# Graph layer with a mixture of experts on one core: gated expert rows added to the output by scatters inside the node loop, instead of a combination of nodes at the end

## The chip, the core and the metric

One core of a Trainium2 chip runs the whole kernel. The metric is the device time of one execution in microseconds, median of several. The engines are named as in the profile: PE (matmul), DVE (vector), ACT (scalar), POOL (GpSimd, which here issues all indirect DMAs), SP (which issues the plain DMAs). "SPq" rows are DMA issues of SP.

## What is computed

6250 nodes of 256 features, 106250 edges, eight experts, two of them for each node:

```
xn = layernorm(x)
neighbor = segment_sum(edge_weight * xn[src], dst)               # gather by edge
g = leaky(xn @ W1.T + b1 + (neighbor + neighbor * xn) @ W2.T + b2);  g = g / |g|
m = layernorm(linear attention of xn) * gamma
x2 = x + g + m
z = layernorm(layernorm(x2));  top-2 of softmax(z' @ Wr + br)    # z' = layernorm(x2)
out = x2 + sum over the node's two experts of  w_e * (gelu(ln_e(z) @ W1_e + b1_e) @ W2_e + b2_e)
```

What matters here is the last line. The rows of an expert are worked on in tiles of 256 rows, and each node's output is its x2 row and two gated rows that come out of two different tiles.

## The kernel before

**Loops.** After the tables of normalised rows and the attention sums are made, one loop runs over 49 tiles of 128 nodes ("node n"). Node n also does part of the edge work: its iteration i = n + 5 gathers 16 x 128 rows of `xn16_table` with 16 indirect DMAs on POOL (`gathers`, two halves h = 0 and 1 of eight, into `got0` and `got1`), and PE multiplies them into windows of the accumulator (`edges(i, 0..3)`: the first two use half 0, the last two half 1). DVE's `adds(i, h)` frees a half and writes the indices of the next (`idx`, L1162), which is what POOL waits for (`s_idx`). Edge iterations end with node 46.

From node 8 on, the router's rows of each node are scattered into `slots` by expert (`scatters`, two indirect DMAs, L703, between the two quarters of POOL's half 0), and full tiles of 256 such rows are worked on inside the same loop: node n carries the up product of tile j = n - 9 and the down product of tile j - 1. 41 tiles are done so (NSEL), and 15 more after the last node (NPOST; "post tiles"), 56 in all (PAIRS), which include padding.

**Order within one node, on each engine.** All engines run an order that is written out by hand; semaphores tie them.
- PE (`node` at L1939): `edges` 0 and 1; `tile_T(j)` (transposes, L1878); `x2_transposed(m)` of the node before; `node_in`; `logits(m)`, which waits for ACT's copy `x2T` (L944); the up products with the node's products between them; `node_mix`; `edges` 2 and 3; `tile_down(j - 1)`.
- ACT (`node` at L894) ends a node with `high_h`, `gated(j - 1)` (L890, the tile's rows times their gates, into `yg`) and the copy `x2T`.
- DVE (`node` at L1483): `adds(i, 0)`, `split_x`, router, front, softmax, leaky, `node_back`, `adds(i, 1)`, the low halves of h (L1402) and `tile_y` (L1421).
- POOL: half 0 of the gathers with the scatters in its middle, then half 1.
- SP: node loads and stores, `tile_w1`, `tile_rows`, `tile_w2` and `y_store`.

**What becomes of a gated tile.** The first 37 tiles (NKEEP) are stored by SP to `y_table` (`y_store`, L510). ACT's `gated(j)` waits until tile j - 1 is stored (`s_ys`), since `yg` is one buffer. The other 19 (NLATE) stay in SBUF (`late`). Then the combination: DVE computes for all nodes where in `y_table` their rows lie (`limits`, `locate`, L1451 to L1469, nine batches), POOL gathers two rows for each node (`combine`, L722), SP reloads the node's output tile (`comb_load`, L548), DVE adds (`comb_add`, L1476 and L1478) and SP stores it again (`comb_store`, L554), for all 49 node tiles, six buffers deep. This starts in node 46 and lies beside nodes 47 and 48 and the post tiles. When all of these stores have landed, POOL adds the 19 late tiles to the output in DRAM, two indirect accumulating scatters for a tile (L748), each pair waiting until the pair before has landed:

```
for k in range(NLATE):
    pool.wait_ge(s_yg, NKEEP + k + 2)
    if k:
        pool.wait_ge(s_add, AD0 + 32 * k)
    for a in range(2):
        pool.indirect_dma_start(out=out[:, :], out_offset=...toki[:, k, a:a + 1]..., in_=late[k][:, a, :], compute_op=ALU.add)
```

Of the kernel before, what the change touches and what calls it, by code (L numbers as in the profile page):

```python
# [13 lines left out]
P = 128  # L14
# [40 lines left out]
YZ = NKEEP * 2 * P  # L55
FAR = 1048576.0
LB = 12
BATCHES = -(-2 * NT // LB)
COMBS = ((1, 3), (2, 3), (3, 2))
NB = 6  # L60


def program(nc, x, src, dst, edge_weight, gnn_W1, gnn_b1, gnn_W2, gnn_b2, Wqkv, Wout, gamma,
# [29 lines left out]
def whole(nc, part, xn_table, xn16_table, slots, ytab, wtab1, wtab2, x, src, dst, edge_weight, gnn_W1, gnn_b1,  # L93
# [15 lines left out]
    def cut(at, n, dt=F32):  # L109
# [128 lines left out]
    toki = dabT[:, 320:320 + 2 * NLATE].bitcast(I32).rearrange("p (s k) -> p s k", k=2)  # L238
    idxc = dabT[:, 360:360 + 2 * NT].bitcast(I32)
    slotall = dabT[:, 460:460 + 2 * NT]  # L240
    shift = wallT[:, 0:2 * NKEEP].rearrange("p (k s) -> p k s", k=2)
    placed = wallT[:, 100:100 + 2 * NT]
    limit = dabT[:, 720:720 + 2 * NKEEP].rearrange("p (k s) -> p k s", k=2)
    g64 = dabT[:, 560:576].rearrange("p (c e) -> p c e", c=KC)
    bT = dabT[:, 576:592].rearrange("p (c e) -> p c e", c=KC)
    cur = sb("cur", [P, NEXP])
# [16 lines left out]
    located = wkv[:, :, :, :].rearrange("p a c n -> p (a c n)").bitcast(F32)  # L263
    comb = [acc_flat[:, 9216 + b * 3 * D:9216 + (b + 1) * 3 * D].rearrange("p (k d) -> p k d", k=3) for b in range(4)]
    comb += [view[:, 0:3 * D].rearrange("p (k d) -> p k d", k=3)
             for view in (srcT[:, :], wT[:, :, :].rearrange("p k t -> p (k t)").bitcast(F32))]
# [111 lines left out]
    s_ys = sem("s_ystored")  # L378
# [3 lines left out]
    s_list, s_pads, s_lc, s_place = sem("s_list"), sem("s_pads"), sem("s_lc"), sem("s_place")  # L382
    s_cg, s_cxl, s_cst = s_got[0][0:NB], s_x[0:NB], s_cl + s_tab[1:3]
    CG0, CX0, CS0 = 16 * EIT, 16, [16 * -(-(NT - b) // XB) for b in range(XB)] + [32 * 4] * 2
    s_cd = sem("s_comb_done")
    s_add, AD0 = s_got[1][NB], 16 * EIT

# [10 lines left out]
    def _(sp):  # L398
# [37 lines left out]
        for k in range(2):  # L436
            sp.dma_start(ytab[YZ + k * P:YZ + (k + 1) * P, :], zeros[:, 0:D]).then_inc(s_ys, 16)
        sp.dma_start(out[N:N + 2 * P, :].rearrange("(a p) d -> p a d", p=P), zeros[:, 0:D].unsqueeze(1).to_broadcast([P, 2, D])).then_inc(s_out, 16)
# [68 lines left out]
        def y_store(j):  # L507

            sp.wait_ge(s_yg, j + 2)
            sp.dma_start(ytab[bass.ds(j * 2 * P, 2 * P), :].rearrange("(a p) d -> p a d", p=P), yg).then_inc(s_ys, 16)  # L510

# [9 lines left out]
        def node(n, s=None, j=None, e=None, combs=(0, 0)):  # L521
# [8 lines left out]
            comb_io(combs[0])  # L530
# [1516 lines left out]
```

## Time and profile before

| | us |
|---|---|
| median of 3 runs | 1884.93 (1880.22 to 1885.21) |
| the profiled execution | 1885.66, its span 1883.5 |
| busy in the span | PE 1455.2, DVE 1305.6, POOL 1152.1, ACT 809.5 |
| chain that ended last, by engine | PE 34%, DMA 18%, DVE 18%, issue 14%, POOL 6%, ACT 5% |

How to read it: every time is counted from the first instruction of one profiled execution. The busy share is an average over stages: in the last two of the page's 40 slices (47 us each) PE is busy 1 tenth and 0, and DMA 3 tenths at 39 GB/s. In the node loop POOL is at 6 to 7 tenths of busy time, but each of its indirect DMAs is followed by 0.30 us that count as idle ("issue"), so that its real occupation is higher than its busy share. "PEclk" is TensorE's granted clock in tenths of its full 2.4 GHz. In the profile's timeline a row has its start, its duration, the engine, the line, what it writes from what, and in brackets the engine's idle time before it and what ended that.

### The profile page before, as it was taken

How to read it: one execution, taken by the hardware profiler on the slowest of the kernel's cores; microseconds unless marked ns; L12 is line 12 of the kernel's file. 1: busy time of each engine (PE TensorE's matmuls, PEld its weight loads, DVE VectorE, ACT ScalarE, POOL GpSimd, SP SyncE). 2: the span in 40 equal slices, each digit the busy share in tenths (PEclk: the TensorE clock that was granted, in tenths of full speed). 3: DMA queues.
4: the chain of work that ended last, by engine and by line, in shares of the span. 5: the costliest groups of instructions: out<-in, count | busy, mean ns of one | idle time of the engine just before them, and what ended most of it. 6: DMA issues, size and time to landing. Idle time of an engine off the chain costs nothing.

```text
span 1883.5 us, 43760 instructions
## 1 busy us (share of the span) xinstructions
PE 1455.2 (77%) x13365; PEld 1204.6 (64%) x13365; DVE 1305.6 (69%) x4205; ACT 809.5 (43%) x1694; POOL 1152.1 (61%) x1101
## 2 busy tenths in 40 slices
PE   2449967877788988999889898988898675766910
PEld 1227746766577777777777787777777554655810
DVE  6965557777778888888888878888878875553400
ACT  1424423343355555555545555555555443433500
POOL 0436677777777777777777776777776433650344
PEclk9769967576778898888888988888888787887965
DMA  6654438778667777676776676677666657997833
GB/s 211 211 175 141 143 104 274 248 242 270 211 196 220 225 217 221 207 217 206 225 225 213 213 216 210 217 226 219 212 211 206 198 163 254 310 254 201 239 39 39
DMA packets 186776, 387.44 MB, mean 206 GB/s; under 512 B 28572, under 2 KB 135086, under 8 KB 170334
## 3 DMA queue, kind: packets, MB, share of 16 engines
q1 hardware_dynamic: 127292, 243.71, 40.4%
q0 software_dynamic: 55680, 140.18, 26.4%
q10 hardware_dynamic: 3746, 2.83, 0.5%
q8 instruction: 30, 0.49, 0.1%
q14 instruction: 28, 0.23, 0.0%
HBM read 313.62 MB, written 72.98 MB: 205 GB/s over the span
## 4 chain that ended last, share of the span: by engine, by line
PE 34%; DMA 18%; DVE 18%; issue 14%; POOL 6%; ACT 5%; SPq 2%; DVEq 2%; ACTq 0%; POOLq 0%
PE bank L1634 32%; DMA stage<-in_L_ffn_W_dram 5%; POOL got L692 4%; DMA out_dram<-acc 3%; DMA out_dram<-got,dabT 2%; DMA stage<-w_table 2%; POOL out_dram L748 2%; DMA out_dram<-arena,dabT 2%; PE bank L1878 1%; DMA got<-xn_table,idx 1%; DMA arena<-slots 1%; DVE arena L1421 1%; ACT arena L864 1%; ACT arena L874 1%; DVE st L1045 1%
## 5 line engine op out<-in xcount | busy, mean ns | idle before, releaser
L692 POOL DMA_INDIRECT got<-xn_table,idx x832 | 857.7, 1031 | 367.8 <-issue 231.0
L1634 PE MATMUL bank<-arena,stage 128*128 128x256 f16 x1968 | 286.3, 304 | 5.0 <-issue 5.0
L1634 PEld LDWEIGHTS bank<-arena,stage 128*128 128x128 f16 x1968 | 217.8, 112 | 64.7 <-issue 16.9
L1634 PE MATMUL bank<-hot,got 128*128 128x64 f16 x4992 | 190.8, 198 | 62.3 <-DMA got<-xn_table,idx 55.2
L1634 PEld LDWEIGHTS bank<-hot,got 128*128 128x128 f16 x4992 | 178.0, 102 | 81.1 <-DMA got<-xn_table,idx 66.3
L1634 PE MATMUL bank<-stage,arena 128*128 128x256 f16 x1968 | 223.1, 274 | 5.3 <-DMA stage<-w_table 5.3
L1634 PEld LDWEIGHTS bank<-stage,arena 128*128 128x128 f16 x1968 | 190.7, 98 | 28.0 <-issue 5.6
L864 ACT ACTIVATE arena<-bank,dabT 128x256 f32<-128x256 f32 x328 | 133.5, 473 | 55.9 <-PE bank L1634 55.0
L1176 DVE TENSOR_TENSOR hot<-mask,wT 128x512 f16<-128x512 f16 x210 | 144.4, 692 | 1.0
L722 POOL DMA_INDIRECT acc<-y_table,dabT x66 | 69.0, 1046 | 107.2 <-DVE acc L1478 74.2
L703 POOL DMA_INDIRECT slots<-row,slot x98 | 101.7, 1038 | 40.3 <-issue 28.9
L924 ACT ACTIVATE sd<-mv,eps 128x1 f32<-128x1 f32 (+1 forms) x147 | 42.5, 289 | 181.1 <-DVE mv L1303 129.1
L1402 DVE TENSOR_TENSOR arena<-arena 128x512 f16<-128x512 f32 x164 | 107.2, 694 | 0.0
L1878 PE MATMUL bank<-ident,arena 128*128 128x128 f32 x224 | 46.1, 342 | 76.8 <-DVE arena L1421 39.5
L1634 PE MATMUL bank<-wqkv,nT 128*128 128x256 f32 (+1 forms) x196 | 97.9, 652 | 0.5 <-ACT nT L899 0.5
L874 ACT ACTIVATE arena<-arena 128x512 f16<-128x512 f32 x164 | 92.9, 613 | 3.2 <-PE bank L1634 1.7
L1878 PEld LDWEIGHTS bank<-ident,arena 128*128 128x128 f32 x224 | 30.7, 171 | 82.3 <-DMA arena<-slots 41.7
L1394 DVE CAST acc<-bank 128x512 f16<-128x512 f32 x15 | 10.4, 692 | 104.8 <-PE bank L1878 89.4
L981 ACT ACTIVATE acc<-bank,dabT 128x256 f32<-128x256 f32 x120 | 49.9, 467 | 75.5 <-PE bank L1634 75.4
L1191 DVE TENSOR_TENSOR acc<-acc,bank 128x128 f32 x208 | 59.5, 286 | 23.1 <-issue 4.7
L1171 DVE TENSOR_TENSOR mask<-iota,dstT 128x512 f16<-128x512 f16 x105 | 72.3, 689 | 2.5
L1634 PE MATMUL bank<-wkv,xT 128*128 128x512 f16 (+1 forms) x294 | 73.1, 386 | 0.3 <-ACT xT L823 0.3
(305 smaller groups left out, 3045.9 us busy)
## 6 DMA issues: line engine op xcount, KB each, us to landing
stage<-w_table SPq DMA_DIRECT2D x96, 1024.0 KB, 6.7
stage<-in_L_ffn_W_dram SPq DMA_DIRECT2D x16, 1024.0 KB, 11.5
w_table<-arena SPq DMA_DIRECT2D x16, 1024.0 KB
arena<-w_table SPq DMA_DIRECT2D x16, 1024.0 KB, 6.9
arena<-slots SPq DMA_DIRECT2D x56, 260.0 KB, 8.9
got<-xn_table,idx POOLq DMA_INDIRECT x832, 3.2
y_table<-xin SPq DMA_DIRECT2D x37, 256.0 KB, 5.3
arena<-in_L_ffn_b_dram SPq DMA_DIRECT2D x56, 128.0 KB, 7.0
```

The source lines that it names most:

```text
L692: pool.indirect_dma_start(out=got[h][:, k, :], out_offset=None, in_=xn16_table[:, :], in_offset=bass.IndirectOffsetOnAxis(ap=idx[h][:, k:k ...
L703: pool.indirect_dma_start(out=slots[:, :], out_offset=bass.IndirectOffsetOnAxis(ap=slot[0:rows, k:k + 1], axis=0), in_=row[0:rows, :], in_ ...
L722: pool.indirect_dma_start(out=comb[b][0:rows, k, :], out_offset=None, in_=ytab[:, :], in_offset=bass.IndirectOffsetOnAxis(ap=idxc[0:rows, ...
L864: last = act.activation(h32[:, 2 * q + c, :], banks[6 + q % 2][:, c * 2 * P:(c + 1) * 2 * P], ACT.Gelu, bias=b1[:, bass.ds(e8[0] + (2 * q ...
L874: act.activation(hhl[:, 0, 2 * q:2 * q + 2, :], h32[:, 2 * q:2 * q + 2, :], ACT.Copy).then_inc(s_hh, 1)
L981: last = act.activation(h32p[:, h, 2 * q + c, :], banks[1 + q][:, c * 2 * P:(c + 1) * 2 * P], ACT.Gelu, bias=b1[:, bass.ds(e8[0] + (2 * q ...
L1171: dve.tensor_tensor(mask[h][:, :, :], iota16[:, :].unsqueeze(1).to_broadcast(shape), dstT[:, t].unsqueeze(2).to_broadcast(shape), ALU.is_e ...
L1176: ins = dve.tensor_tensor(hot[h][:, k - 1, :, :], mask[h][:, :, :], wT[:, k - 1, t].unsqueeze(2).to_broadcast(shape), ALU.mult)
L1191: dve.tensor_tensor(view, view, psE[h][:, g * KC * W:(g + 1) * KC * W].rearrange("p (c w) -> p c w", c=KC), ALU.add).then_inc(s_acc, 1)
L1402: last = dve.tensor_tensor(split[:, 1, two_, :], wide[:, two_, :], split[:, 0, two_, :], ALU.subtract)
L1634: return pe.matmul(o, lhsT, rhs, start=start, stop=stop, **kw)
L1878: last = pe.transpose(bank[:, (2 * c + a) * P:(2 * c + a + 1) * P], xe[:, h, a, c * P:(c + 1) * P], ident[:, :])
```

## The change

No combination any more. `y_table`, `limits`, `locate`, `combine`, `comb_add`, `comb_load`, `comb_store` and `y_store` are gone, and every one of the 56 tiles is added to the output by two accumulating scatters (`tile_out` on POOL), in the order of the tiles, each waiting for the landing of the one before. 35 of them are issued inside the loop, in iterations i = 17 (TLAG) to 51, of tile i - 17, between POOL's half 0 and half 1; two more stand after the loop, before the scatters of nodes 45 and 46, and 19 behind the scatters of node 48. The token numbers that address them (`toki`) are now kept for each tile by `tile_gates` (one more small DVE instruction in each node) and copied at the node's end to a fixed place (`tokens_next`). `gated(j)` on ACT waits for the landing of tile j - 1's adds in place of its store. The loops end one node later, since nodes 46 to 48 have no parts of the combination. The rows of `out` behind the nodes, which take what padding rows add, are cleared by two DMAs, one of SP and one of POOL.

```diff
@@ sync
-        for k in range(2):
-            sp.dma_start(ytab[YZ + k * P:YZ + (k + 1) * P, :], zeros[:, 0:D]).then_inc(s_ys, 16)
...
-                if not_first(j) and not (isinstance(j, int) and j > NKEEP):
-                    y_store(j - 1)
-            comb_io(combs[1])
@@ gpsimd
+        def tile_out(j, source, tok=None):
+
+            pool.wait_ge(s_yg, j + 2)
+            if tok is None:
+                tok = toki[:, j, :]
+            else:
+                pool.wait_ge(s_tok, j + 1)
+            pool.wait_ge(s_out, 16 * j + 16 * SEL0 + 16 if not (isinstance(j, int) and j >= NSEL) else 16 * NT + 16)
+            pool.wait_ge(s_add, 32 * j + 16)
+            pool.sem_inc(s_hold, 1)
+            for a in range(2):
+                pool.indirect_dma_start(out=out[:, :], in_=source[:, a, :], in_offset=None, compute_op=ALU.add,
+                                        out_offset=bass.IndirectOffsetOnAxis(ap=tok[:, a:a + 1], axis=0)
+                                        ).then_inc(s_add, 16)
...
-        with pool.Fori(CTX_IT + 3, EIT) as i:
+        with pool.Fori(CTX_IT + 3, TLAG) as i:
             gathers(i, 0, lambda: scatters(i - (CTX_IT + 3)))
             gathers(i, 1)
...
+        with pool.Fori(TLAG, EIT) as i:
+            gathers(i, 0, lambda: scatters(i - (CTX_IT + 3)))
+            tile_out(i - TLAG, yg, tokn)
+            gathers(i, 1)
+        for m in range(EIT - CTX_IT - 3, NT):
+            if m - (EIT - CTX_IT - 3) + EIT - TLAG < NKEEP:
+                tile_out(m - (EIT - CTX_IT - 3) + EIT - TLAG, yg)
+            scatters(m)
+        for j in range(NKEEP, PAIRS):
+            tile_out(j, late[j - NKEEP])
@@ scalar, gated(j)
-                act.wait_ge(s_ys, 32 + 16 * j)
+                act.wait_ge(s_add, 32 * j + 16)
@@ vector
+            dve.tensor_scalar(toki[:, bass.ds(j, 1), :].rearrange("p a b -> p (a b)"), xe[:, h, :, D], 0.0, None, op0=ALU.add)
...
+        def tokens_next(j):
+
+            dve.wait_ge(s_add, 32 * j + 16)
+            dve.tensor_copy(tokn[:, :], toki[:, bass.ds(j, 1), :].rearrange("p a b -> p (a b)")).then_inc(s_tok, 1)
...
-            if batch is not None:
-                locate(batch)
-                comb_add(combs[0])
...
+                if i is not None and not_first(j):
+                    tokens_next(j - 1)
```

POOL's loop before, from its first quarter of half 0 to its end (`got<-xn_table,idx` are the gathers, `slots<-row,slot` the scatters of a node's router rows):

```order
L692 DMA got<-xn_table,idx 128x512 [waits s_idx]
L692 DMA got<-xn_table,idx 128x512 x3
L700 REGISTER_ALU
L703 DMA slots<-row,slot 52480x260 [waits s_slot]
L703 DMA slots<-row,slot 52480x260
L692 DMA got<-xn_table,idx 128x512 x4
L689 REGISTER_ALU
L692 DMA got<-xn_table,idx 128x512 [waits s_idx]
L692 DMA got<-xn_table,idx 128x512 x7
L711 REGISTER_ALU
```

And the same place now (`out_dram<-xin,dabT` are the accumulating scatters out of `yg`):

```order
L630 DMA got<-xn_table,idx 128x512 x4
L651 REGISTER_ALU
L655 REGISTER_ALU [waits s_tile_yg]
L656 ISA [waits s_tokens_next]
L657 ISA [waits s_out]
L660 DMA out_dram<-xin,dabT 6506x256 [waits s_added]
L660 DMA out_dram<-xin,dabT 6506x256
L627 REGISTER_ALU
L630 DMA got<-xn_table,idx 128x512 [waits s_idx]
L630 DMA got<-xn_table,idx 128x512 x7
```

Two indirect DMAs with four waits stand between the last gather of half 0 and the first of half 1; all else on POOL's loop is in its old place.

ACT at the end of a node in the loop, before (`xin<-arena,dabT` is `gated`, `x2T<-bank` the copy that PE's logits wait for):

```order
L874 ACTIVATE arena<-arena 128x512 [waits s_tile_gelu]
L888 ISA [waits s_tile_gates,s_tile_y1]
L890 ISA [waits s_ystored]
L890 ACTIVATE xin<-arena,dabT 128x256
L890 ISA
L890 ACTIVATE xin<-arena,dabT 128x256
L944 ACTIVATE x2T<-bank 128x256 [waits s_x2T]
```

And now:

```order
L803 ACTIVATE arena<-arena 128x512 [waits s_tile_gelu]
L817 ISA [waits s_tile_gates,s_tile_y1]
L819 ISA [waits s_added]
L819 ACTIVATE xin<-arena,dabT 128x256
L819 ISA
L819 ACTIVATE xin<-arena,dabT 128x256
L873 ACTIVATE x2T<-bank 128x256 [waits s_x2T]
```

No instruction moved here; the semaphore that counted the stores of tiles now counts the landings of their adds, and the copy to `x2T` stands behind that wait as it did before.

## Rows read from the trace of the kernel before

**Rows 1.** Busy time by stage: stage, length, busy (instructions), granted clock, DMA share, GB/s
```profile
547.60:1440.00 892.40, 807.67 (x8015) 686.37 (x8015) 724.41 (x2591) 468.74 (x1015) 639.86 (x631) 0.87 0.70 216
...
1466.30:1498.00 31.70, 21.01 (x134) 17.21 (x135) 28.93 (x86) 14.47 (x31) 16.46 (x16) 0.77 0.58 189
1498.00:1526.20 28.20, 20.67 (x133) 17.03 (x134) 23.14 (x80) 13.51 (x29) 12.28 (x13) 0.80 0.70 219
...
1571.50:1797.40 225.90, 179.93 (x1500) 153.42 (x1500) 100.78 (x235) 97.48 (x208) 83.43 (x74) 0.89 0.83 243
1798.10:1883.50 85.40, 0.00 (x0) 0.00 (x0) 0.00 (x0) 0.89 (x2) 39.15 (x26) 0.51 0.36 40
```

**Rows 2.** Waits of POOL, 600 to 1500 us: sum, times, longest
```profile
POOL got L692 <- DVE idx L1162: 66.9, 33, 3.1
```

**Rows 3.** Timeline of POOL in one node of the loop
```profile
1004.60 1.40 POOL L692 DMA_INDIRECT got<-xn_table,idx  x1 [2.43 <-DVE idx L1162]
...
1020.96 1.00 POOL L703 DMA_INDIRECT slots<-row,slot  x1 [0.30 <-issue]
...
1027.39 0.95 POOL L692 DMA_INDIRECT got<-xn_table,idx  x1 [0.30 <-issue]
1030.20 1.40 POOL L692 DMA_INDIRECT got<-xn_table,idx  x1 [1.85 <-DVE idx L1162]
```

**Rows 4.** Timeline of ACT at the end of a node
```profile
1006.62 0.91 ACT L890 ACTIVATE xin<-arena,dabT 128x256 f32<-128x256 f32 x2 [1.61 <-DVE arena L1421]
1007.43 0.36 ACT L944 ACTIVATE x2T<-bank 128x256 f32<-128x256 f32 x1
```

**Rows 5.** Timeline of PE: logits, last gathers used, next transposes
```profile
1007.85 0.66 PE L1634 MATMUL bank<-wr,x2T 128*128 128x8 f32 x4 [0.26 <-ACT x2T L944]
...
1030.70 0.35 PE L1634 MATMUL bank<-hot,got 128*128 128x64 f16 x6 [0.19 <-DMA got<-xn_table,idx]
1032.11 1.08 PE L1878 MATMUL bank<-ident,arena 128*128 128x128 f32 x4 [1.05 <-DVE arena L1421]
```

**Rows 6.** Timeline of DVE: back part of a node, next indices
```profile
1021.67 0.43 DVE L1275 BATCH_NORM_STATS2 bn<-bank 128x6 f32<-128x256 f32 x1 [1.84 <-PE bank L1634]
...
1029.21 0.17 DVE L1162 TENSOR_SCALAR idx<-srcT 128x8 int32 x1
```

**Rows 7.** Timeline of SP's DMA issues: the loop's weight loads
```profile
1020.91 0.34 SPq L471 DMA_DIRECT2D stage<-w_table  x1
...
1030.15 0.34 SPq L483 DMA_DIRECT2D stage<-w_table  x1
```

**Rows 8.** DMA issues in the loop: times, KB, median us to landing
```profile
stage<-w_table SPq DMA_DIRECT2D x66, 1024.0 KB, 6.8
```

**Rows 9.** Timeline of POOL: accumulating scatters, beside and after the last post tiles
```profile
1751.51 1.55 POOL L748 DMA_INDIRECT out_dram<-got,dabT  x1 [5.78 <-DMA out_dram<-got,dabT]
...
1771.98 1.55 POOL L748 DMA_INDIRECT out_dram<-got,dabT  x1 [7.85 <-DMA out_dram<-got,dabT]
...
1782.47 1.55 POOL L748 DMA_INDIRECT out_dram<-got,dabT  x1 [7.09 <-DMA out_dram<-got,dabT]
...
1790.55 1.55 POOL L748 DMA_INDIRECT out_dram<-got,dabT  x1 [4.67 <-DMA out_dram<-got,dabT]
...
1873.37 1.55 POOL L748 DMA_INDIRECT out_dram<-hot,dabT  x1 [2.96 <-DMA out_dram<-hot,dabT]
1875.22 1.55 POOL L748 DMA_INDIRECT out_dram<-hot,dabT  x1 [0.30 <-issue]
```

**Rows 10.** Timeline of PE: up products of post tiles 3, 10, 13, 14
```profile
1597.28 4.09 PE L1634 MATMUL bank<-acc,arena 128*128 128x256 f16 x36
...
1722.67 6.91 PE L1634 MATMUL bank<-acc,stage 128*128 128x256 f16 x36 [12.78 <-DMA stage<-w_table]
...
1759.60 4.09 PE L1634 MATMUL bank<-acc,arena 128*128 128x256 f16 x36
...
1770.52 4.09 PE L1634 MATMUL bank<-acc,stage 128*128 128x256 f16 x36
```

**Rows 11.** Timeline of DVE: the list of post tiles is ready
```profile
1539.70 0.18 DVE L1580 CAST dabT<-dabT 128x30 int32<-128x30 f32 x1
```

**Rows 12.** Timeline of SP's DMA issues between the last node and the post tiles
```profile
1543.45 0.34 SPq L489 DMA_DIRECT2D arena<-in_L_ffn_b_dram  x1
...
1554.32 11.13 SPq L598 DMA_DIRECT2D slots<-padrow  x8
```

More of the change, by code:

```diff
@@ L381, in whole @@
     s_Y, s_y1, s_yg, s_gt, s_gc = (sem(f"s_tile_{n}") for n in ("Y", "y1", "yg", "gates", "gc"))
[L382 to L386, printed above, removed]
+    s_list, s_pads, s_lc = sem("s_list"), sem("s_pads"), sem("s_lc")
     def not_first(j):
@@ L582, in _ @@
         node(SEL0 + 1, s=1, j=0)
-        with sp.Fori(SEL0 + 2, FULL - 2) as n:
+        with sp.Fori(SEL0 + 2, FULL - 1) as n:
             node(n, s=n - SEL0, j=n - (SEL0 + 1))
-        n = FULL - 2
-        node(n, s=n - SEL0, j=n - SEL0 - 1)
-        for t in range(NB - 1):
-            comb_load(t)
-        node(FULL - 1, s=NSEL - 2, j=NSEL - 3, combs=COMBS[0])
-        node(FULL, s=NSEL - 1, j=NSEL - 2, combs=COMBS[1])
+        for n in range(FULL - 1, NT):
+            node(n, s=n - SEL0, j=n - SEL0 - 1)
         tile_w2(NSEL - 1)
-        comb_io(COMBS[2][0])
         sp.wait_ge(s_list, 1)
@@ L750, in _ @@
-        pool.wait_ge(s_add, AD0 + 32 * NLATE)
     @block.scalar
@@ L956, in _ @@
         node(SEL0 + 1, SEL0, j=0)
-        with act.Fori(SEL0 + 2, FULL - 2) as n:
+        with act.Fori(SEL0 + 2, FULL - 1) as n:
             node(n, n - 1, j=n - (SEL0 + 1))
-        for n in range(FULL - 2, NT):
+        for n in range(FULL - 1, NT):
             node(n, n - 1, j=n - SEL0 - 1)
@@ L1291, in node_back @@
             if j is not None:
-                tile_gates(j, 0, j - NKEEP if isinstance(j, int) and j >= NKEEP else None)
+                tile_gates(j)
             fill(i, 0, (2,))
@@ L1542, in _ @@
         node(SEL0 + CTX_IT + 2, SEL0 + 1, SEL0, s=1, j=0)
-        with dve.Fori(SEL0 + 2, FULL - 2) as n:
+        with dve.Fori(SEL0 + 2, FULL - 1) as n:
             node(n + (CTX_IT + 1), n, n - 1, s=n - SEL0, j=n - (SEL0 + 1))
-        n = FULL - 2
-        limits()
-        node(EIT - 1, n, n - 1, s=n - SEL0, j=n - SEL0 - 1)
-        locate(0)
-        locate(1)
-        node(None, FULL - 1, FULL - 2, s=NSEL - 2, j=NSEL - 3, batch=2, combs=COMBS[0])
-        node(None, FULL, FULL - 1, s=NSEL - 1, j=NSEL - 2, batch=3, combs=COMBS[1])
+        for n in range(FULL - 1, NT):
+            node(None, n, n - 1, s=n - SEL0, j=n - SEL0 - 1)
         j = NSEL - 1
@@ L1589, in _ @@
             low_h(j, q, h32, hhl)
-        locate(4)
-        comb_add(COMBS[2][0])
         tile_y(j, 0, j + 1, banks[5])
-        for b in range(5, BATCHES):
-            locate(b)
-        comb_add(COMBS[2][1])
         def loads(s):
@@ L1976, in _ @@
         node(SEL0 + CTX_IT + 2, SEL0 + 1, SEL0, j=0)
-        with pe.Fori(SEL0 + 2, FULL - 2) as n:
+        with pe.Fori(SEL0 + 2, FULL - 1) as n:
             node(n + (CTX_IT + 1), n, n - 1, j=n - (SEL0 + 1))
-        for n in range(FULL - 2, NT):
-            node(EIT - 1 if n == FULL - 2 else None, n, n - 1, j=n - SEL0 - 1)
+        for n in range(FULL - 1, NT):
+            node(None, n, n - 1, j=n - SEL0 - 1)
         j = NSEL - 1
```

140 lines of the change are left out of this document (17 added, 123 removed).

## The prediction

> **What bounds the kernel now.** I read the busy time by stage first, because the change takes work out of the end and puts work into the loop. Its last stage is 85.4 us without PE or DVE: only POOL's 38 accumulating scatters [rows 1]. Before it 225.9 us pass over the 15 post tiles, PE busy 180 of them, DMA at 0.83. The node loop has 892.40 us for 35 nodes, 25.50 us each, and is bound by a ring of PE and DVE: from PE's logits (1007.85) its products and DVE's back part run to the next indices at 1029.21, and on to the transposes of the next node at 1032.11 [rows 5, 6]. So each stage has its own limit, and the page's shares say little.
>
> Next I read POOL in the loop. Per node it has 18 indirect DMAs: 639.86 us over 35 nodes is 18.28 us of busy time, and 18 gaps of 0.30 us make 23.7 us of the 25.5 [rows 1, 3]. What is left is the wait for half 1's indices, 66.9 us in 33 times, 2.0 us each [rows 2]. That is POOL's whole reserve. Last, PE takes the last gather of half 0 at 1030.70 and only 1 us later starts the transposes [rows 5]: there is little reserve behind POOL either.
>
> **The end.** Before, DVE's last tile result is ready at 1798.10 and the span ends 85.4 us later [rows 1]. Now the adds run along with the tiles. A pair of scatters costs 1.55 + 0.30 + 1.55 of issue, and 2.96 us after the second one's end the next pair starts where nothing else runs: 6.4 us [rows 9]. Beside the post tiles' weight loads it was 3.4 + 4.67 to 3.4 + 7.85, that is 8.1 to 11.3, mean 9.8 over the four rows. Post tiles come every 10.9 us at best (below), so POOL keeps up, but the last two tiles come closely, since there is no up product after the 15th: I give the last pair 1.8 us of waiting for the one before, 6.4 for itself, and 3.8 us from the last landing to the end of the span (1875.22 + 1.55 + 2.96 = 1879.7, against 1883.5). That is 12.0 us in place of 85.4: **-73.4**. Ends: 10 and 22 us (a backlog of one slow pair), so -75 to -63.
>
> **The post tiles.** From the 3rd up product to the 14th are 1770.52 - 1597.28 = 173.2 us for 11 tiles, 15.7 each; in the last of them, when the combination's traffic is over, they follow after 10.9 us [rows 10]. In between PE waits for weights, 12.78 us before the 10th [rows 10]. The combination's loads, stores and gathers go, 4 x 128 KB for each node tile, and the adds stay, which ran beside the 10.9 us tiles as well. I take 11.2 us a tile: 11 x 4.5 = **-50**. Bounds: -53 at 10.9; -25 if weights set a rate of 13.5.
>
> **Between the last node and the post tiles.** The list of post tiles is ready at 1539.9 [rows 11], SP's last necessary issue before it is at 1543.45, but the pad stores start at 1554.32, behind combination stores that wait for DVE's nine batches and adds [rows 12]. Without them they start at about 1545.3, and the row load of the first post tile waits for them: **-9** (bounds 0 and -11).
>
> **Nodes 47 and 48** carry DVE's batches and adds and take 31.7 and 28.2 us [rows 1]. They have no edge work and should not need more than a loop node's 25.5: 6.2 + 2.7 = **-9** (bounds -3 and -14). DVE's `locate` work in the later stage hides behind nothing else and is in the 9 us above. The two cleared blocks of `y_table` at the start are worth about 1 us, and one small DVE instruction more in each node about the same the other way: nothing.
>
> **The loop, first limit: POOL.** Two scatters of 1.55 us with 0.30 each are 3.7 us more in each of 35 nodes [rows 9]. 23.7 + 3.7 = 27.4 us, against 25.5. The reserve of 2.0 hides half of it. If POOL alone binds, that is +1.9 us x 35 = +66. Queued behind the adds are half 1's gathers and, through them, the next half 0, which PE needs first in its node.
>
> **The loop, second limit: a ring through the adds' landing.** `gated` of the next tile now waits on ACT until the pair has landed. It stands at the end of ACT's node, at 1006.62 in these rows, and POOL's pair would start only at about 1002.5, when the last gather of half 0 is out (1004.60 less the idle 2.43 us, and 0.3) [rows 3]. Before, the store that ACT waited for was a node old; now the landing is some us late. Behind `gated` on ACT is the copy to `x2T`, and PE's logits wait for that (1006.62 to 1007.85, 1.2 us) [rows 4, 5]. So the ring goes: logits, 22.35 us to the first gather of half 1 (1030.20) [rows 3, 5]; 18 DMAs with 17 gaps, 18.28 + 5.1 = 23.4 us; 0.3; the pair's landing L; 1.3 to the logits, which are those of two nodes later. Node time = (47.35 + L) / 2. With L = 6.4 it is 26.9, less than POOL's 27.4; with 8.1, 27.7; with 9.8, 28.6; with 11.3, 29.3. DVE's new copy at the node's end waits for the same landing, which costs nothing more: it has 2.2 us of work before it needs the logits' result, and POOL needs its indices only after half 1's eight gathers.
>
> Which L? The first weight load of the node (1020.91) has landed by 1027.7, at a median of 6.8 us, and the second is issued at 1030.15 [rows 7, 8]. The pair would start about 18 us after the logits, near 1026 on the clock of these rows, so its first half falls into the end of one load, its landing into the start of the next. I take the mildest of the pairs that ran beside weights, 8.1 us: node time 27.7, +2.2 us x 35 = **+77**. Bounds: +60 (POOL's reserve turns out 0.2 us larger) and +133 (L = 11.3).
>
> Two rules of the Trainium skill speak on L. In the trace a pair beside weights takes 1.7 to 4.9 us longer to land than a lone one [rows 9]. "DMA: Bandwidth & Descriptors", Queues, rings and completion order, has each DMA engine serve the queue rows in turn by packets, so that a pair issued among megabyte loads shares the engines with them; by that rule the trace agrees, and the sum would go to the upper end, +98 or more. The same page, Anatomy of one DMA, fits a DMA's time as about 2.0 us and its bytes at 436 GB/s; for 128 KB that is an estimate of 2.3 us, so L would be 5.7, the second ring would never bind and the sum would be +66. The trace's lone pair is slower than that, 2.96 us after the issue's end.
>
> **Sum.** 1885.66 - 73.4 - 50 - 9 - 9 + 77 = 1821.3 in the profiled execution's terms. That execution stands 0.7 us above the median of the runs, so 1821.
>
> **The rivals.**
> A. The forecast, L about 8: 1821, its own range 1806 to 1838. Chance 0.50.
> B. Only POOL binds: L at 7.4 or less. For it: the gap between the two weight loads and the 2.96 us of lone pairs. Against it: DMA share 0.70 in the loop. Node time 27.4, 1885.7 - 141.4 + 66 = 1810, 1800 with the upper bounds of the gains. Chance 0.15.
> C. The pair lands as slowly as amid the post tiles, L = 9.8 to 11.3: node time 28.6 to 29.3, +108 to +133, 1852 to 1877. For it: both megabyte loads are issued within 10 us around the pair [rows 7]. Against it: the post stage's share is 0.83, the loop's 0.70 [rows 1]. Chance 0.17.
> D. Slower than before: the ring through ACT costs more than the end gives. The gains are 141.4 us, 4.04 a node; the node time would have to pass 29.5, so L 11.7 us. There also DVE's indices for half 0 come too late for POOL (from 12 us on), which lengthens the ring further. At L = 13 it is 30.2 us a node, +164, 1908. For it: an accumulate reads the output's row before it writes, and no row shows one beside random gathers; against it: the longest pair seen is 11.3. Chance 0.08.
> E. The post tiles don't quicken beyond 13.5 us a tile, because weights of 2 MB each set their rate: 1846. Against it: tiles that follow after 10.9 us with adds beside them [rows 9, 10]. Chance 0.08.
> The remaining 0.02 is no change.
>
> **How the numbers follow.** A, B, C and E are faster: 0.90. Within 0.3% (5.7 us, about what a measurement of this kernel tells from no change): 0.02, the upper edge of C. Slower: 0.08, D. The range 1800 to 1868 takes in A, B, E and two thirds of C.
>
> **What would show it.** The first step is right if POOL no longer waits for `idx` before half 1, and the second if ACT's `gated` waits for DMA landings on `out_dram` in each node, PE's logits for ACT's `x2T`, and the node takes 27.4 to 28.3 us; a node time of 27.4 with no such wait is B. L is read from the start of a node's first add to `gated`. After the last node PE's up products should follow each other in about 11 us with hardly a wait for weights, and the span should end about 12 us after DVE's last `tile_y`. The prediction fails if the loop's nodes pass 29.5 us or if the post tiles stay above 14 us.

## The result: 0.8% faster, where 3.4% was forecast

The changed kernel takes 1867.76 us (median of four runs, 1866.76 to 1869.27), the kernel before beside it 1883.55 us; the ratio is 0.992, 95% interval 0.990 to 0.994. The forecast was 1821. Its profiled execution has a span of 1867.5 us, and by that one span the gain is 16.0 us, made of two large parts: the node loop lost 129.2 us and everything behind it won 145.0 (the remaining 0.2 lies ahead of the loop).

| stretch, from PE's transposes of one node or tile to another's | before | after | difference | forecast |
|---|---|---|---|---|
| 35 nodes of the loop | 893.2 | 1022.4 | +129.2 | +77 |
| nodes 47 and 48 | 60.0 | 47.5 | -12.5 | -9 |
| last node to the first post tile | 45.2 | 38.1 | -7.1 | -9 |
| post tiles up to the third up product | 25.8 | 23.6 | -2.2 | 0 |
| up products of post tiles 3 to 14 | 173.2 | 120.1 | -53.1 | -50 |
| up product 14 to DVE's last result | 27.5 | 27.5 | 0 | 0 |
| DVE's last result to the end | 85.4 | 15.3 | -70.1 | -73.4 |

### The profile page after: what moved, and what is told of

Its sections match the earlier page's. It is cut to its first block and busy times, and to the rows that moved or that the text cites. A ratio compares the mean times of both kernels' runs of the same rounds, so it can differ in the third digit from the quotient of the medians.

```text
span 1867.5 us, 43728 instructions
## 1 busy us (share of the span) xinstructions
PE 1445.0 (77%) x13365; PEld 1208.3 (65%) x13365; DVE 1244.5 (67%) x4130; ACT 804.7 (43%) x1694; POOL 1169.4 (63%) x1078
## 5 line engine op out<-in xcount | busy, mean ns | idle before, releaser
L630 POOL DMA_INDIRECT got<-xn_table,idx x832 | 854.1, 1027 | 334.5 <-issue 234.9
L1512 PE MATMUL bank<-hot,got 128*128 128x64 f16 x4992 | 185.7, 198 | 43.6 <-DMA got<-xn_table,idx 38.1
L1512 PEld LDWEIGHTS bank<-stage,arena 128*128 128x128 f16 x1968 | 190.9, 98 | 29.9 <-issue 7.2
L641 POOL DMA_INDIRECT slots<-row,slot x98 | 103.3, 1054 | 102.2 <-DVEq L1295 78.8
L660 POOL DMA_INDIRECT out_dram<-xin,dabT x76 | 123.8, 1629 | 44.3 <-issue 22.2
L1512 PE MATMUL bank<-wr,x2T 128*128 128x8 f32 (+1 forms) x196 | 46.9, 349 | 121.3 <-ACT x2T L873 120.1
L1512 PEld LDWEIGHTS bank<-wr,x2T 128*128 128x128 f32 (+1 forms) x196 | 42.2, 301 | 138.0 <-ACT x2T L873 138.0
L819 ACT ACTIVATE xin<-arena,dabT 128x256 f32<-128x256 f32 x76 | 34.5, 500 | 183.9 <-DMA out_dram<-xin,dabT 149.4
L1346 DVE COPY dabT<-dabT 128x2 int32 x37 | 9.0, 242 | 103.5 <-DMA out_dram<-xin,dabT 103.5
```

Source lines behind the costliest of these rows:

```text
L630: pool.indirect_dma_start(out=got[h][:, k, :], out_offset=None, in_=xn16_table[:, :], in_offset=bass.IndirectOffsetOnAxis(ap=idx[h][:, k:k ...
L641: pool.indirect_dma_start(out=slots[:, :], out_offset=bass.IndirectOffsetOnAxis(ap=slot[0:rows, k:k + 1], axis=0), in_=row[0:rows, :], in_ ...
L660: pool.indirect_dma_start(out=out[:, :], in_=source[:, a, :], in_offset=None, compute_op=ALU.add, out_offset=bass.IndirectOffsetOnAxis(ap= ...
L819: last = act.activation(dst_[:, a, :], y[:, a, :], ACT.Copy, scale=gates[:, bass.ds(j, 1), a:a + 1].rearrange("p a b -> p (a b)"))
L1512: return pe.matmul(o, lhsT, rhs, start=start, stop=stop, **kw)
```

## The profile after

Busy time by stage, in the columns of [rows 1]: first the same 892.4 us of the loop, then the post tiles, and the end.

```profile
547.60:1440.00 892.40, 717.47 (x7029) 611.23 (x7028) 638.38 (x2342) 410.40 (x893) 664.48 (x615) 0.82 0.64 189
...
1680.90:1852.10 171.20, 166.58 (x1500) 148.36 (x1500) 75.38 (x165) 95.81 (x208) 45.68 (x30) 0.98 0.79 233
1852.10:1867.50 15.40, 0.00 (x0) 0.00 (x0) 0.11 (x1) 0.91 (x2) 3.16 (x3) 0.57 0.22 26
```

In the loop PE does 7029 matmuls in the time in which it did 8015 [rows 1]: it falls behind by 12%. POOL's busy time rises only from 639.86 to 664.48 us, though each node now has 20 indirect DMAs and not 18, so POOL isn't what binds all the time. The post tiles have PE busy 167 of 171 us at a granted clock of 0.98, and the end is short.

The waits of the loop between 600 and 1400 us, after (sum, times, longest):

```profile
ACT xin L819 <- DMA out_dram<-xin,dabT: 117.0, 14, 9.5
...
PE bank L1512 <- ACT x2T L873: 92.9, 18, 7.5
DVE dabT L1346 <- DMA out_dram<-xin,dabT: 81.3, 14, 6.9
...
POOL slots L641 <- DVEq L1295: 22.3, 13, 2.3
```

ACT waits for the landing of the adds 14 times in 27 nodes, so in every other node, 8.4 us each, and PE then waits for ACT. Before, there was no such wait, and POOL's wait for indices was its reserve [rows 2]; POOL now also waits for DVE ahead of `slots` scatters, 22.3 us, each time in the node that follows a slow pair. The node times alternate, most of them like 25.4, 32.7, 25.4, 32.9 us: 29.21 on the mean, against an even 25.5 before.

One such ring (a chain of waits that closes on itself) in the timeline after, from a waiting node to the next one that waits. L630 is a gather, L641 a `slots` scatter, L660 an add, L451 and L463 the two weight loads of a node, L819 `gated`, L1346 DVE's copy of the token numbers:

```profile
1092.56 1.64 POOL L660 DMA_INDIRECT out_dram<-xin,dabT  x1 [0.30 <-issue]
1094.38 0.34 SPq L463 DMA_DIRECT2D stage<-w_table  x1
1094.50 1.58 POOL L660 DMA_INDIRECT out_dram<-xin,dabT  x1 [0.30 <-DVE idx L1090]
...
1103.45 0.91 ACT L819 ACTIVATE xin<-arena,dabT 128x256 f32<-128x256 f32 x2 [8.17 <-DMA out_dram<-xin,dabT]
1103.46 0.22 DVE L1346 COPY dabT<-dabT 128x2 int32 x1 [5.63 <-DMA out_dram<-xin,dabT]
...
1104.67 1.02 PE L1512 MATMUL bank<-wr,x2T 128*128 128x8 f32 x4 [5.95 <-ACT x2T L873]
...
1121.95 1.64 POOL L660 DMA_INDIRECT out_dram<-xin,dabT  x1 [0.30 <-issue]
...
1126.46 0.34 SPq L463 DMA_DIRECT2D stage<-w_table  x1
...
1126.86 1.42 POOL L630 DMA_INDIRECT got<-xn_table,idx  x1 [1.38 <-DVE idx L1090]
...
1128.83 0.91 ACT L819 ACTIVATE xin<-arena,dabT 128x256 f32<-128x256 f32 x2 [1.59 <-DVE arena L1353]
...
1151.33 1.64 POOL L660 DMA_INDIRECT out_dram<-xin,dabT  x1 [0.30 <-issue]
1152.37 0.34 SPq L463 DMA_DIRECT2D stage<-w_table  x1
...
1161.97 0.91 ACT L819 ACTIVATE xin<-arena,dabT 128x256 f32<-128x256 f32 x2 [8.66 <-DMA out_dram<-xin,dabT]
...
1163.19 1.02 PE L1512 MATMUL bank<-wr,x2T 128*128 128x8 f32 x4 [6.42 <-ACT x2T L873]
```

The reader is to see the ring of the prediction, step by step: logits 1104.67, 22.2 us to the first gather of half 1, 24.5 us of POOL to the pair at 1151.33, then 10.6 us until `gated` at 1161.97, and 1.2 us to the logits at 1163.19. That is 58.5 us for two nodes, 29.3 each. Over the 14 waiting nodes between 600 and 1400 us the four steps are 22.5, 24.1, 10.4 and 1.2 us on the mean; the third, from the pair's first start to `gated`, is the L of the prediction. In the nodes between, `gated` has nothing to wait for: the pair of 1121.95 has landed within 6.9 us. One thing that differs is the second weight load (L463): it follows the first start of a slow pair by 0.6 to 2.3 us, and of the other by 4.5 to 5.1. The load itself keeps its place, 21.0 to 22.6 us behind its node's logits; it is the pair that moves, 20.4 us behind the logits when it is slow and 17.4 when it isn't.

Behind the loop, the up products of post tiles 3 and 14, and the last pair of adds, after:

```profile
1704.59 4.09 PE L1512 MATMUL bank<-acc,arena 128*128 128x256 f16 x36
...
1824.68 4.09 PE L1512 MATMUL bank<-acc,stage 128*128 128x256 f16 x36
...
1855.24 1.55 POOL L660 DMA_INDIRECT out_dram<-hot,dabT  x1 [3.09 <-DMA out_dram<-hot,dabT]
1857.10 1.56 POOL L660 DMA_INDIRECT out_dram<-hot,dabT  x1 [0.30 <-issue]
```

They answer to [rows 9, 10]: 120.1 us for eleven tiles, 10.9 each, and the last pair waits 3.09 us for the one before it. From the end of its second issue, 1858.66, to the end of the span are 8.8 us, where the forecast had 6.8. Between the last node and the post tiles DVE casts the list at 1656.30 and SP starts the pads 6.0 us later, where there were 14.6 before [rows 11, 12]:

```profile
1656.30 0.18 DVE L1471 CAST dabT<-dabT 128x30 int32<-128x30 f32 x1
```

```profile
1662.28 10.00 SPq L540 DMA_DIRECT2D slots<-padrow  x8
```

## The experiments

The question was where the 129 us of the loop come from, and why a pair takes 10.4 us. All kernels but the last are the changed kernel with one idea edited; in them DVE's copy of the token numbers, where it is kept, is written as an addition of 0.0, of the same size. In the three with two buffers one of the clears at the start is also split in three, so that a wait can count a pair further back, and the loops of the engines that use the second buffer are unrolled by two. "Pair to `gated`" is the mean over the pairs that are waited for. "Node" is the mean of the same 35 nodes, from PE's transposes at 570 to 582 us on. "Waits" are those between 600 and 1400 us.

| kernel | us | ratio to before, 95% | node, us | pair to `gated`, us |
|---|---|---|---|---|
| changed | 1867.8 | 0.990 to 0.994 | 29.21 | 10.4, ACT waits in 14 of 27 nodes |
| pair behind half 1 | 1857.5 | 0.982 to 0.987 | 28.80 | no wait |
| no adds in the loop | 1751.3 | 0.927 to 0.931 | 25.82 | |
| two buffers of both | 1807.0 | 0.956 to 0.960 | 27.33 | hardly a wait |
| two of gated rows only | 1889.1 | 0.999 to 1.003 | 29.9 | 10.3 to DVE's copy, DVE waits in 13 of 26 |
| second weight load 64 KB | 1804.4 | 0.956 to 0.960 | 27.35 | 5.9, every node |
| plain scatters | 1833.3 | 0.972 to 0.976 | 28.13 | 8.05, in 14 of 28 |
| two of token numbers only | 1865.1 | 0.989 to 0.993 | 28.98 | 10.4 in 14 of 27, 7.0 to 7.3 in 4 more |
| no adds, no token copy | 1751.0 | 0.928 to 0.932 | 25.78 | |
| second weight load after the landing | 1805.3 | 0.954 to 0.960 | 27.35 | 5.9, every node |
| before, with the token line | 1895.6 | 1.004 to 1.008 | 25.96 | |

### No adds in the loop

The adds of the first 37 tiles are left out, with the waits on them; the four late ones and the post tiles' stay.

```diff
             gathers(i, 0, lambda: scatters(i - (CTX_IT + 3)))
-            tile_out(i - TLAG, yg, tokn)
             gathers(i, 1)
```

> Leaves out the adds of the first 37 tiles (their rows don't reach the output) and the waits for them; all else is as in the kernel after, the last 19 tiles are added. If the whole loss in the loop is the adds', nodes are back at 25.5 us: 35 x 3.7 = -129, 1738 us, and the end keeps its full gain of 145 us against before. Rival (part of the loop's loss is from the other edits there, the gates' extra instruction and the copy of tokens): nodes stay above 26, 1755 or more.

Measured: 1751.3 us, node 25.82, between the two expectations. The adds cost 29.21 - 25.82 = 3.39 us a node, 119 us in all. About 10 us of the loop's loss are something else, and the forecast had put the rest of the edits at nothing.

### No adds, and no token copy

```diff
-                if i is not None and not_first(j):
-                    tokens_next(j - 1)
```

> As the run without the loop's adds (1751 us, node 25.82 us against 25.52 before), but DVE's copy of the token numbers is left out too; the line that writes the token numbers in tile_gates stays. Theory, that the copy is what costs 0.3 us a node, at the end of DVE's node ahead of the next indices: node 25.5 us, kernel 1741 us. Rival, that the 0.3 us come from the new line in tile_gates, ahead of the layer norm's back part: node 25.8, kernel 1751 us.

Measured: 1751.0 us, node 25.78. The copy costs nothing in a loop without adds, the rival holds as far as this goes, and the line that writes the token numbers in `tile_gates` is suspected.

### The kernel before, with the token line

```diff
+            else:
+                dve.tensor_scalar(idxc[:, bass.ds(j * 2, 2)], xe[:, h, :, D], 0.0, None, op0=ALU.add)
```

> The kernel before, with one DVE instruction more in each node of the loop: the line in tile_gates that writes a tile's token numbers, here to an unused place. Nothing else changes. Theory, that this line is what costs 0.26 to 0.3 us a node in the runs without the loop's adds (25.78 and 25.82 against 25.52): node 25.8 us, kernel 1893 us against 1883.5, ratio 1.005. Rival, that it hides and something else of the change costs it: node 25.5 us, kernel 1883 us, ratio within 0.998 to 1.002.

Measured: 1895.6 against 1885.5 us beside it, ratio 1.006 (1.004 to 1.008), as the theory had it; node 25.96 in the profiled execution, which at 1899.5 us is 4 us above the median. One DVE instruction on two columns in each node costs 10 us. It stands ahead of DVE's layer norm, in the ring of PE and DVE that bounds the kernel before, which would explain why nothing hides it; no run moved it elsewhere. In the run without adds and without the copy a node is 0.26 us longer than before, 9 us in all.

### Two buffers of both

Gated rows and token numbers get two buffers each, by the tile's parity, so that `gated` and DVE's copy wait for a pair that is a node older. The second buffer of the rows lies in a part of `xin` that was free.

```diff
-    yg = xin[:, :, :]...
+    ygs = [xin[:, 2 * k:2 * k + 2, :]... for k in range(2)]
...
-    tokn = dabT[:, 432:434].bitcast(I32)
+    tokns = [dabT[:, 432 + 2 * k:434 + 2 * k].bitcast(I32) for k in range(2)]
...
-            tile_out(i - TLAG, yg, tokn)
+                tile_out(i - TLAG, ygs[c_], tokns[c_])
```

> Two buffers each for the gated rows and the token numbers, by the tile's parity, so that gated and the token copy wait for the adds of tile j - 2, which landed a node ago; the place of the pair on POOL is as in the kernel after. Ring theory: POOL binds at 27.4 us a node (23.7 + 3.7), every node alike instead of 25.4 and 32.7 in turn: -1.8 x 35 = -63, 1805. Rival 1 (slow memory traffic): 1868. If gathers of half 1, held up behind the pair, are what PE waits for, the node time stays at 28.5 or more: 1843.

Measured: 1807.0 us, node 27.33, as the theory had it on the mean. The nodes aren't alike, as it had expected, but between 25.2 and 30.6 us; why was not looked into. POOL's share of these nodes, between 600 and 1500 us (busy us and mean ns of one, then its idle time and what ended it):

```profile
L631 POOL DMA_INDIRECT got<-xn_table,idx x527 | 524.7, 996 | 160.6 <-issue 154.2 <-DVEq L1303 4.6 <-DVE idx L1098 1.8
L661 POOL DMA_INDIRECT out_dram<-xin,dabT x65 | 109.9, 1691 | 19.8 <-issue 17.4 <-DVE idx L1098 2.4
L642 POOL DMA_INDIRECT slots<-row,slot x66 | 67.3, 1020 | 20.1 <-issue 20.1
```

Busy and idle time add up to 902 of 900 us, and the idle part is 0.30 us for each DMA: POOL does next to nothing but issue. This is the limit that the prediction computed as 27.4, and the ring through the landing is gone.

### Two buffers of gated rows only

```diff
-            tile_out(i - TLAG, yg, tokn)
+                tile_out(i - TLAG, ygs[c_], tokn)
```

> Two buffers for the gated rows alone; the token numbers have one, so DVE's copy at the node's end still waits for the landing of the pair just issued, ACT doesn't. The prediction said that DVE's wait costs nothing beside ACT's. By its numbers the ring through DVE is only 0.6 us shorter than that through ACT (landing + 2.5 us to the logits' first reader instead of + 3.1): node time 28.9 instead of 29.2, 1857. Rival (only ACT's wait matters): as with both doubled, 1805.

Measured: 1889.1 us, ratio 0.999 to 1.003, node 29.9, alternating 25.4 and 34.5. Both theories missed. ACT waits no more; DVE does:

```profile
DVE dabT L1354 <- DMA out_dram<-xin,dabT: 79.3, 13, 6.4
```

One such node in the timeline, up to DVE's next wait, and the granted clock of its first 17 us (last but two columns):

```profile
1104.76 1.64 POOL L661 DMA_INDIRECT out_dram<-xin,dabT  x1 [0.30 <-issue]
...
1109.82 1.02 PE L1524 MATMUL bank<-wr,x2T 128*128 128x8 f32 x4
...
1114.64 0.17 DVE L1354 TENSOR_SCALAR dabT<-dabT 128x2 int32 x1 [5.88 <-DMA out_dram<-xin,dabT]
...
1118.34 2.72 PE L1524 MATMUL bank<-arena,stage 128*128 128x256 f16 x12 [4.97 <-issue]
...
1140.53 1.41 POOL L631 DMA_INDIRECT got<-xn_table,idx  x1 [3.83 <-DVE idx L1098]
...
1164.53 1.63 POOL L661 DMA_INDIRECT out_dram<-xin,dabT  x1 [0.30 <-issue]
...
1174.71 0.17 DVE L1354 TENSOR_SCALAR dabT<-dabT 128x2 int32 x1 [6.19 <-DMA out_dram<-xin,dabT]
```

```profile
1109.80:1127.10 17.30, 12.25 (x45) 8.87 (x46) 10.15 (x45) 5.13 (x9) 12.05 (x13) 0.50 0.54 141
```

PE has its logits in time, at 1109.82, and then stands for 4.97 us in the middle of the node, because what DVE prepares for the up products is queued behind the copy's wait. The granted clock is 0.50, the 1.2 GHz level, from the logits through the stall and 8.8 us beyond it. So DVE's wait closes a ring of its own: from the copy 25.9 us to the first gather of half 1, 24.0 us of POOL to the next pair, 10.2 us until the next copy that waits, 60.1 us for two nodes, a little more than ACT's 58.5. In the changed kernel the two waits end at the same moment (1103.45 and 1103.46), and the second one is hidden by the first.

### Two buffers of token numbers only

```diff
-            tile_out(i - TLAG, yg, tokn)
+                tile_out(i - TLAG, yg, tokns[c_])
```

> Two buffers for the token numbers, still one for the gated rows: DVE waits for the landing of a pair that is a node older, ACT as in the changed kernel. Theory, that the ring through ACT's gated sets the node: nothing changes, node 29.1 to 29.3 us, kernel 1862 to 1872 us, ACT still waits for out_dram in every other node and DVE in none. Rival, that DVE's wait had a share in the ring: node 28.5 us or less, kernel 1845 us or less.

Measured: 1865.1 us, node 28.98. ACT still waits, DVE in no node:

```profile
ACT xin L825 <- DMA out_dram<-xin,dabT: 124.9, 18, 9.2
```

As the theory had it. Four of the 18 waits are of another kind than in the changed kernel: there ACT waits for a pair that starts 4.4 us ahead of the second weight load, and such a pair takes 7.0 to 7.3 us.

```profile
1120.43 1.63 POOL L661 DMA_INDIRECT out_dram<-xin,dabT  x1 [0.30 <-issue]
...
1124.79 0.34 SPq L463 DMA_DIRECT2D stage<-w_table  x1
...
1127.69 0.91 ACT L825 ACTIVATE xin<-arena,dabT 128x256 f32<-128x256 f32 x2 [1.99 <-DMA out_dram<-xin,dabT]
```

With ACT's ring in place DVE's wait is worth some 0.2 us a node at most, and the two kernels' intervals overlap. Taking away either wait leaves the kernel where it was (or slower); both must go.

### The pair behind half 1

```diff
             gathers(i, 0, lambda: scatters(i - (CTX_IT + 3)))
-            tile_out(i - TLAG, yg, tokn)
             gathers(i, 1)
+            tile_out(i - TLAG, yg, tokn)
```

with `TLAG` one less, so that each pair belongs to the tile before.

> The pair of adds stands behind POOL's half 1 instead of before it, and one iteration earlier (tile i - 16), so that it is issued about 10 us into a node and its landing is over long before ACT's gated of the next tile. Same instructions in number. Ring theory (node time is half of 47.35 plus the landing, because gated waits for the landing and PE's logits for what stands behind gated): the wait is gone, POOL's own 27.4 us or the ring through the gathers' landing (about 27.2) binds, 27.5 us a node against 29.2, so about -60 us: 1808. Rival 1 (the loop is longer because the accumulating traffic slows gathers and weight loads, wherever it stands): 1868, no change. Rival 2 (each add's issue costs POOL more than 1.85 us in the loop, POOL alone binds at 29): no change either. ACT should wait for out_dram landings in no node.

Measured: 1857.5 us, node 28.80; neither the 1808 nor the 1868 of the expectation. ACT waits for the adds in no node, as expected, but the node is 1.4 us longer than POOL's limit (27.35, below), and the nodes still alternate, most of them like 26.3 and 31.7. The waits, and POOL at the two halves:

```profile
PE bank L1512 <- DMA got<-xn_table,idx: 115.1, 63, 4.0
POOL got L630 <- DVE idx L1090: 43.3, 20, 4.5
```

```profile
1010.97 1.39 POOL L630 DMA_INDIRECT got<-xn_table,idx  x1 [3.07 <-DVE idx L1090]
...
1021.61 1.64 POOL L660 DMA_INDIRECT out_dram<-xin,dabT  x1 [0.30 <-issue]
...
1025.43 1.02 POOL L630 DMA_INDIRECT got<-xn_table,idx  x1 [0.30 <-issue]
```

Between the halves POOL has to wait for DVE's indices anyway; there the pair fills a hole, and behind half 1 it doesn't. The wait of 3.07 us is still there, and the pair's 3.8 us delay the gathers of half 0, for which PE then waits. POOL's 43.3 us of waiting are 1.6 us a node, about what the node has above POOL's limit. The expectation had forgotten that POOL's reserve is in one place only.

### The second weight load cut to 64 KB

The rest of these weights is not loaded, so the loop's tiles are computed with what lay there before.

```diff
-            sp.dma_start(wb[h][:, 2 * W1N:2 * W1N + 2 * W2N], wtab2[bass.ds(e * P, P), :])...
+            w2c = 2 * W2N if isinstance(j, int) else 256
+            sp.dma_start(wb[h][:, 2 * W1N:2 * W1N + w2c], wtab2[bass.ds(e * P, P), 0:w2c])...
```

> The second weight load of each loop node is cut from 1 MB to 64 KB (so the tile results of the loop aren't the reference's); all else stays as in the changed kernel. What is disputed is why a pair of adds takes 10.3 us from its start to ACT's gated in every other node and not the 8.1 of the prediction. Theory: the pair is issued just before that load and shares the DMA engines with it. Then L falls to 7.5 to 8.5 us, the node time to (48.1 + 8) / 2 = 28.0 us (48.1 being the rest of the measured ring of two nodes), and the kernel to 1868 - 35 x 1.2 = 1826 us. Rival: the pair is slow by itself, through the gathers of half 1 that POOL issues behind it. Then L stays at 10, the node at 29.2, and the kernel at 1866 us.

Measured: 1804.4 us, node 27.35, an even one. The theory's direction holds, and more of it than expected: a pair takes 5.9 us, not 7.5 to 8.5.

```profile
1089.17 1.64 POOL L661 DMA_INDIRECT out_dram<-xin,dabT  x1 [0.30 <-issue]
1091.00 0.34 SPq L464 DMA_DIRECT2D stage<-w_table  x1
...
1095.14 0.91 ACT L820 ACTIVATE xin<-arena,dabT 128x256 f32<-128x256 f32 x2 [3.25 <-DMA out_dram<-xin,dabT]
```

The small load is issued at the same place as the large one, 1.8 us behind the pair's start, so it is its traffic that costs the pair 4.5 us. POOL's gathers behind the pair are all there, and the rival falls. With L = 5.9 the ring through ACT is (47.9 + 5.9) / 2 = 26.9 us a node, less than POOL's limit.

### The second weight load after the landing

All the work is done; SP only holds the load back until the pair has landed.

```diff
                 sp.wait_ge(s_Y, j + 1)
+                if not isinstance(j, int):
+                    sp.wait_ge(s_add, 32 * j - 16)
```

> The changed kernel with one line more: in the loop SP issues the second weight load only when the pair of adds that gated waits for has landed. All work is done. Theory, that this load's traffic is what makes L 10.3 us instead of 6 (5.95 with the load cut to 64 KB, node 27.35, kernel 1804): L about 6, node 27.3 to 27.5 us (POOL's limit), kernel 1800 to 1812 us, since the load is issued about 4 to 6 us later and its products start some 15 us after that. Rival, that the load, or what stands behind it on SP, then comes late: PE waits for weights or for the next node's loads, node 28.5 us or more, kernel 1845 us or more.

Measured: 1805.3 us, ratio 0.957 (0.954 to 0.960), node 27.35, as the theory had it. One wait recovers 62.5 us of the 129 that the loop had lost:

```profile
1088.60 1.64 POOL L662 DMA_INDIRECT out_dram<-xin,dabT  x1 [0.30 <-issue]
...
1094.46 0.91 ACT L821 ACTIVATE xin<-arena,dabT 128x256 f32<-128x256 f32 x2 [3.12 <-DMA out_dram<-xin,dabT]
1094.49 0.34 SPq L465 DMA_DIRECT2D stage<-w_table  x1
1095.68 1.02 PE L1514 MATMUL bank<-wr,x2T 128*128 128x8 f32 x4 [0.89 <-ACT x2T L875]
```

The load starts at 1094.49, the moment in which `gated` does, and no engine waits for it between 600 and 1400 us.

### Plain scatters

The loop's scatters store the gated rows instead of adding them.

> The loop's scatters store the gated rows instead of adding them (the output isn't the reference's); order, waits and bytes written are those of the changed kernel. Issue should fall from 1.63 us to about 1.0, as for the slots scatters, which takes 1.2 us from the ring of two nodes. Theory, that the landing is slow because of what runs beside it: L about 9.1, node 28.6 us, kernel 1868 - 35 x 0.6 = 1847 us. Rival, that the accumulate's reading of the output's rows before the write makes the landing slow: L about 7, node 27.5 us, kernel about 1808 us.

Measured: 1833.3 us, node 28.13, between the two expectations and nearer the theory's. The pair's two issues take 1.00 and 1.11 us in place of 1.64 and 1.58, and the pair takes 8.05 us in place of 10.4 until `gated`: 1.1 us less of issue and 1.3 us less of landing.

```profile
681.05 1.00 POOL L660 DMA_INDIRECT out_dram<-xin,dabT  x1 [0.30 <-issue]
682.36 1.11 POOL L660 DMA_INDIRECT out_dram<-xin,dabT  x1 [0.31 <-issue]
```

```profile
ACT xin L819 <- DMA out_dram<-xin,dabT: 91.7, 14, 7.6
```

These are one pair's issues, and the wait of ACT. So adding has a price of its own, but with it gone ACT still waits in every other node, and the weight load's traffic, 4.5 us, is the larger part.

## Why the prediction was wrong

The sum was -141.4 + 77; measured it is -145.0 + 129.2 (and 0.2 ahead of the loop). Each step in turn:

- **The end, post tiles, last nodes**: right. -70.1 for -73.4, -53.1 for -50, -7.1 for -9, -12.5 for -9. The adds beside the post tiles are hidden: PE follows at 10.9 us a tile, as in the lines above. Of the end, 2.1 us more passed from the last add to the end of the span, and the last pair started 1.3 us later than forecast, behind the one before it.
- **First limit, POOL**: right. 27.4 us a node computed, 27.33 to 27.35 measured in the three kernels in which ACT's ring is gone or shorter. From 25.52 that is +64 us, against the +66 of the forecast.
- **Second limit, the ring through the landing**: the ring is there, with the members that the prediction named. Read from the traces, members and L are 47.9 + 10.4 in the changed kernel, 29.2 a node (29.21 measured), 48.0 + 8.05 with plain scatters, 28.0 (28.13), and 47.6 + 10.4 with two buffers of token numbers, 29.0 (28.98). With L = 5.9 the sum is 26.9, below POOL's limit (27.35). The prediction expected ACT to wait in each node; it waits in every other one. That leaves the sum over two nodes as it is, but not the place of the pair: the slow pair follows the in-between node's logits after 22.5 + 24.1 - 26.2 = 20.4 us (26.2 from the logits before to these), where the prediction, with all nodes alike, had 18.
- **"Which L?" is the step that failed.** "I take the mildest of the pairs that ran beside weights, 8.1 us": L is 10.4. The prediction had put the pair's start at 1026, some 4 us ahead of the second weight load (1030.15) [rows 7], and took it for half out of the load's way. In the slow nodes the pair starts 0.6 to 2.3 us ahead of that load, and the load's traffic delays it by 4.5 us. That is shown by two kernels: with 64 KB in place of 1 MB, and with the whole load behind the landing, L is 5.9 and the node 27.35. The first weight load stands 7.1 us ahead of the pair in both, as in the slow nodes (6.6 to 8.5), so it isn't the cause. At the distance that the prediction had assumed, 4.4 us, a pair takes 7.0 to 7.3 us in the kernel with two buffers of token numbers, so 8.1 would have been too much there; it was the place that was wrong, and with it the choice of the row. Of the 52 us by which the loop was missed, L makes 40 (2.3 / 2 x 35) and the other members of the ring 10: they measure 22.5, 24.1 and 1.2 us, 47.9 where the prediction had 47.35. Rival C had the mechanism and, with L from 9.8 to 11.3, the size (1852 to 1877); its chance was 0.17. The +98 that the prediction gave for the queue rule follows from no L that it names: 9.8 is +108, its own figure in C.
- **"One small DVE instruction more in each node ... nothing"**: wrong by 9 to 10 us in the two kernels where it could be seen, the one before with the line added and the one without adds. The cover named for it, two cleared blocks at the start, is no cover for something that repeats 35 times. What it costs in the changed kernel itself, where other limits lie above, no run shows.
- **"DVE's new copy ... costs nothing more"**: true of the changed kernel (28.98 against 29.21 without its wait), but for another reason than its 2.2 us of other work: ACT's wait, which ends at the same time, hides it. Alone it costs as much (29.9).

By parts, in this order, the loop's 129 us are 9.1 for the token line and what else is in the run without adds and copy (25.78 - 25.52), 55.0 for POOL's limit (27.35 - 25.78), and 65.1 for the weight load beside the pair (29.21 - 27.35), each times 35.

On the last of these the trace and the Trainium skill can be laid side by side. A pair takes 5.9 us where the second load isn't beside it: 3.5 us of issue and some 2.4 us of landing. The Trainium skill, "DMA: Bandwidth & Descriptors", Anatomy of one DMA, fits a DMA at about 2.0 us and its bytes at 436 GB/s, an estimate of 2.3 us for 128 KB, which agrees. With the load beside it the same landing takes 6.9 us, and there it is what the Trainium skill says in the same page's other section, Queues, rings and completion order, that the trace agrees with: each DMA engine serves the queue rows in turn, by packets. The prediction named both sections of the Trainium skill and took its L from neither.

What stays open: how L depends on the distance between pair and load. There are four points, 5.9 us without the load, 7.0 to 7.3 with the load 4.4 us behind, 10.4 with it 0.6 to 2.3 us behind, and at most 6.9 with it 4.5 us behind in the changed kernel, but the load was not moved step by step. Nor was it looked into why 8.8 us pass from the last issue to the end of the span, where the kernel before has 6.7.

The best versions are the two at 1805 and 1807 us, with the second weight load behind the landing or with two buffers of both. Their intervals overlap, and both stand at POOL's limit; the first needs one more wait on SP, the other a second buffer of each and unrolled loops on three engines.

## What to carry to other kernels

When a wait moves from a transfer that is long over to one that has just been issued, its landing becomes part of a ring, and what else is issued within a few microseconds of it sets its length: order the large loads behind the small transfer that somebody waits for. Where two engines wait for the same landing, count both waits as rings of their own, since taking one away shows the other. And an instruction of 0.2 us isn't to be taken for free in a node when the engine that runs it is a member of the ring that binds.

## What the runs showed of the hardware

- A pair of 128-row adds of 1 KB rows takes 5.9 us from its first start to the release of the engine that waits, 7.0 to 7.3 us when a 1 MB load is issued 4.4 us behind that start, and 10.4 us (9.8 to 11.5) when it is issued 0.6 to 2.3 us behind.
- An indirect DMA that adds occupies POOL for 1.55 us at the quiet end and 1.63 us in the loop, one that only stores for 1.0 to 1.1 us, a gather for 1.0 us, each with 0.30 us behind it.
- Under the ring over two nodes the nodes alternate, 25.4 and 32.7 us. But alternation alone is no sign of that ring: with the pair behind half 1 nothing waits for a landing of adds, and the nodes are 26.3 and 31.7. Even ones (27.3) were seen in the two kernels with the second load small or held back.
- With a stall of 5 us in the middle of PE's node the granted clock stayed at 0.50, the 1.2 GHz level, for the 17.3 us from the logits on. In the changed kernel PE's wait stands ahead of the logits and PE works without a stall after it; there the clock is 0.63 on the mean of the first 7.3 us and 1.00, the 2.4 GHz level, in the next 7:

```profile
1104.67:1112.00 7.33, 7.33 (x38) 5.90 (x38) 6.58 (x23) 2.27 (x5) 5.54 (x6) 0.63 0.34 103
1112.00:1119.00 7.00, 6.92 (x77) 5.83 (x76) 4.99 (x26) 5.71 (x14) 4.08 (x4) 1.00 0.31 78
```
